# GpSimd weights the four states of a quad in one instruction of 4x768 instead of two of 2x768

## The chip, the cores and the metric

The kernel runs on the eight cores of one Trainium2 chip. Each core runs the same program on its own inputs; the time of a run is the device time of the slowest core. Three timed runs of the kernel before gave 2155.24 us in the median (2153.68 to 2158.01).

## The reference, cut to what matters

The network is a convolution and scan layer, an attention layer and a mixture of experts over 2 images of 2304 tokens and 256 channels. The change lies in the selective scan of the first layer, which runs once forward and once backward over the tokens:

```python
def selective_scan(u, delta, A, Bm, Cm, D):
    dA = jnp.exp(jnp.einsum('bdl,dn->bldn', delta, A))
    dBu = jnp.einsum('bdl,bnl,bdl->bldn', delta, Bm, u)

    def comb(c1, c2):
        a1, h1 = c1
        a2, h2 = c2
        return (a1 * a2, a2 * h1 + h2)
    _, h = jax.lax.associative_scan(comb, (dA, dBu), axis=1)
    y = jnp.einsum('bldn,bnl->bdl', h, Cm)
    return y + D[None, :, None] * u
```

There are 512 channels d and 16 states n. The state h of each channel and state is a first-order recurrence over the tokens. The output y of a channel is the sum over its 16 states of h times C, and C depends on state and token alone.

## The kernel before, in words

`scan_stage` (from line 1079) holds this. Each core scans all 512 channels of its image in both directions. A step is one direction, one of three spans of 768 tokens (`SPAN`), and one of four tiles of 128 channels: 2 x 3 x 4 = 24 steps (`STEPS`). A step has 16 items of 128x768, in four quads of four (`QUAD`). In quad m, partition 32s+c of item g holds state 4m+s of channel 32g+c of the tile, so one quad covers four states of all 128 channels. That makes 384 items and 96 quads. The text numbers the quads from 0 through the whole stage; item n belongs to quad n // 4.

For item n the engines do this, each in its own order, held together by semaphores:

- ScalarE (`make_decay`, L1291) writes the decay into one of four buffers, after scan n-4. Behind it on the same engine stand parts of other work: scaled copies for the last quad of a step (`copy`, L1470), diagonals for the first three quads (`build`, L1277), and the last column of each scanned quad (`keep_last`, L1299).
- TensorE (`make_drive`, L1246 to L1269) writes the input term of the recurrence, called the drive, into one of three pairs of PSUM banks. It waits for scan n-3. In the first three quads of a step a drive is 24 small products (L1266, 48 records in the trace), in the last quad six transposes (L1262).
- VectorE runs the scan (L1544) into slot n % 8 of `h`. From item 8 on it waits until GpSimd is done with the slot's last content (L1541), and for the drive and the decay.
- GpSimd multiplies two scanned items by the row of C (L1518), from `h` into the same slots of `hc`. It waits for both scans (L1516) and for the sum of the quad that used the slots of `hc` before (L1512).
- TensorE sums a quad over its states (`sum_quad`, L1411 to L1426, products at L1423), after waiting for all of the quad's multiplications (L1420).

Order on TensorE is written out by hand in the loop at L1446 to L1454. `LAG` is 4, so the sum of quad k stands directly behind the drive of item 4k+7, the last item of quad k+1, and directly ahead of the drive of item 4k+8:

```python
            for n in range(DRIVES, LAST + LAG):
                if n < LAST:
                    make_drive(pe, n)
...
                if n >= LAG and (n - LAG) % QUAD == QUAD - 1:
                    sum_quad((n - LAG) // QUAD)
```

In the last quad of a step `add_skip` (L1435) stands behind the drive of item 13, and in the backward direction `add_forward` (L1442) behind that of item 14. After a step's last sum the finished sums are read: by ScalarE (L1481) in the forward direction, by VectorE with the gate (`multiply_gate`, L1528) behind scan 4 of the next step in the backward one. `load_rows` (L1236) reloads rows of C on the sync queue once they have been used.

Of the kernel before, what the change touches and what calls it, by code (L numbers as in the profile page):

```python
# [27 lines left out]
DT = INNER // P  # L28
# [1043 lines left out]
QUAD = 4  # L1072
# [6 lines left out]
def scan_stage(nc, block, sems, w, xpad, u_first, consts, u_dram, delta_dram, duT_dram, bc_dram, sz_dram, ydir_dram,  # L1079
               gates):  # L1080

    with ExitStack() as room:
# [13 lines left out]
        RING = 2 * QUAD  # L1096
        DIRECTIONS = 2
        LAG = 4
        PAIR = 2

        ITEMS = QUADS * QUAD
        STEPS = [(d, r, t) for d in range(DIRECTIONS) for r in range(SPANS) for t in range(DT)]
# [133 lines left out]
        def load_rows(sp, row, m):  # L1236
            d, r = ROWS_OF[row]
            if row:

                sp.wait_ge(weighted, (ROW_ITEMS * (row - 1) + ITEMS * (DT - 1) + QUAD * (m + 1)) // PAIR)  # L1240
            for s in range(QUAD):
# [101 lines left out]
        def first_drives(pe):  # L1343
            for n in range(DRIVES):
                make_drive(pe, n)

        before = gates(Ahead(load_first, load_first_rows, clamp_rates, exponential_rates, negate_rates, build_first,
                             first_decays, make_skip, first_drives))
# [61 lines left out]
        def _(pe):  # L1410
            def sum_quad(quad):  # L1411
# [5 lines left out]
                if quad == 0:  # L1417
                    pe.wait_ge(consts_in, 32)
                    pe.wait_ge(before.turn_done, 6 * DIRECTIONS * DT)
                pe.wait_ge(weighted, QUAD // PAIR * (quad + 1))  # L1420
                for c in range(2):
# [79 lines left out]
        @block.gpsimd  # L1501
        def _(pool):
            pool.wait_ge(before.log_done, DIRECTIONS * DT)
            for n in range(0, LAST, PAIR):
                q, o = divmod(n, ITEMS)
                row, t = divmod(q, DT)
                m, g = divmod(o, QUAD)
                if t == 0 and g == 0:
                    pool.wait_ge(rows_in[m], 16 * QUAD * (row + 1))
                if n >= RING:  # L1510

                    pool.wait_ge(summed, n // QUAD - 1)  # L1512
                if n in (2, 6):

                    pool.wait_ge(before.turn_mm, 6 * DIRECTIONS * DT - (6 if n == 2 else 0))
                pool.wait_ge(scanned, n + PAIR)  # L1516
                slots = slice(n % RING, n % RING + PAIR)
                pool.tensor_tensor(hc[:, slots, :], h[:, slots, :], crep[:, m:m + 1, :].broadcast_to([P, PAIR, SPAN]),  # L1518
                                   ALU.mult).then_inc(weighted, 1)
# [1108 lines left out]
def conv_attn_hybrid_kernel(nc, x, w, out):  # L2628
# [12 lines left out]
    with ExitStack() as kept:  # L2641
        out_stored = kept.enter_context(nc.semaphore("out_stored"))
        with ExitStack() as front:
            xpad, u_first, ident, w_xp, convw, cols = (
                front.enter_context(nc.sbuf_tensor(name, shape, FP32))
                for name, shape in (("xpad", [P, DT, TOKENS + 2 * PAD]), ("u_first", [P, len(CONVS_FIRST), TOKENS]),
                                    ("front_ident", [P, P]), ("front_w_xp", [P, DT, 5 * RANK]),
                                    ("front_convw", [P, DT, TAPS]), ("front_cols", [P, 2, DT])))
            consts = (ident, w_xp, convw, cols)
            sort_stage(nc, x, w, xtok, xpad, sz, u_first, consts)  # L2650
            with ExitStack() as sems, nc.Block() as block:
                scan_stage(nc, block, sems, w, xpad, u_first, consts, u, delta, duT, bc, sz, ydir,
                           lambda ahead: gates_stage(nc, block, sems, w, xpad, u, delta, duT, bc, u_first, consts, ahead))

        own = kept.enter_context(nc.sbuf_tensor("own", [ROWS, RT, DIM], FP32))

        with nc.sbuf_tensor("vaug", [P, VALUE * (1 + HEADS * TT)], FP32, side="right") as vpadded:
            project_stage(nc, w, ydir[1], xtok, vpadded, own, qrows, kparts)

            expert_weights = [kept.enter_context(nc.sbuf_tensor(f"expert_{name}", shape, FP32))  # L2660
                              for name, shape in (("raw", [P, 2 * EXPERT_HALF]), ("high", [P, 2, 2 * EXPERT_HALF]),
                                                  ("low", [P, 2, 2 * EXPERT_HALF]))]

            ysums = kept.enter_context(nc.sbuf_tensor("ysums", [HEADS, HEAD_DIM + 1, OWN], FP32))
            attention_stage(nc, w, qrows, kparts, vpadded, ysums, expert_weights)
        ffn_stage(nc, w, ysums, own, expert_weights, gates, out, out_stored)
# [64 lines left out]
```

## Time and profile before

| what | value |
|---|---|
| median of three timed runs | 2155.24 us |
| the profiled execution, its own time | 2162.19 us |
| span of its slowest core, core 3 | 2160.1 us |
| spans of the eight cores | 2142.2 to 2160.1 us |
| mean granted TensorE clock of the cores | 0.918 to 0.932 |
| GpSimd busy in the whole span | 695.5 us (32%) |
| VectorE busy | 1774.5 us (82%) |
| TensorE busy | 1826.8 us (85%) |
| ScalarE busy | 1602.5 us (74%) |

Busy shares cover the whole span, while the scan is a third of it: 481.73 to 1184.3 us on core 3. In a timeline, a line is a run of like instructions: its start, the length of the run, the engine, line, operation and shapes, the count, and in brackets the idle time ahead of it and what ended it. Consecutive instructions overlap a little in the records (a scan's record is 1.79 us long, and the next starts 1.71 us after it), so starts are the safer measure of a rate.

### The profile page before, as it was taken

The numbers are of one execution on the slowest core, as the hardware profiler recorded it, in microseconds if no ns is written. First come the engines' busy times: TensorE is split into PE (matmuls) and PEld (weight loads), VectorE is DVE, ScalarE is ACT, GpSimd is POOL, SyncE is SP. The second block draws the span as 40 slices with busy tenths as digits, with TensorE's granted clock in tenths as the row PEclk, the third lists the DMA queues.
The fourth block names the chain that finished last, engine by engine and source line by source line (L and its number), as shares of the span: only waits on it lengthen the run. The fifth ranks groups of instructions, "written<-read, shape, count | busy, mean of one in ns | idle before, by whom it ended". The sixth has DMA issues, their size and how long they took to land. (4 is left out here: it accounts for less than half of the span.)

```text
span 2158.9 us, 73983 instructions; the slowest of 8 cores (2142.2 to 2160.1 us)
## 1 busy us (share of the span) xinstructions
PE 1826.8 (85%) x33360; PEld 1385.0 (64%) x33360; DVE 1774.5 (82%) x1722; ACT 1602.5 (74%) x2224; POOL 695.5 (32%) x218
## 2 busy tenths in 40 slices
PE   6789966338999999999998764999999999969998
PEld 4589923237777777777775642545555555549998
DVE  6877889998999999999998585878888888856675
ACT  5875568798989898889864165989999999942222
POOL 0000010008999999999998031000000000000000
PEclk8788978559999999999999986999999999979999
DMA  4000035374444435465641423000100000012220
GB/s 121 1 15 30 30 114 189 118 193 111 120 120 106 127 99 140 114 156 135 156 127 40 164 82 112 27 25 28 29 28 28 29 28 29 21 48 85 94 97 16
DMA packets 113531, 179.99 MB, mean 83 GB/s; under 512 B 18232, under 2 KB 77384, under 8 KB 110848
## 3 DMA queue, kind: packets, MB, share of 16 engines
q1 hardware_dynamic: 113216, 175.27, 28.5%
q8 instruction: 261, 4.28, 0.9%
q14 instruction: 54, 0.44, 0.1%
HBM read 121.69 MB, written 52.66 MB: 81 GB/s over the span
## 5 line engine op out<-in xcount | busy, mean ns | idle before, releaser
L1518 POOL TENSOR_TENSOR s_hc<-s_h,s_crep 128x1536 f32<-128x1536 f32 x192 | 662.4, 3487 | 235.9 <-DVE s_h L1544 234.9
L2154 ACT ACTIVATE s_probs<-s_ps 128x1536 f32<-128x1536 f32 (+1 forms) x448 | 576.3, 1492 | 24.9 <-PE s_ps L2271 24.4
L2309 PE MATMUL s_ps<-s_probs,vaug 128*6 128x288 f32 (+8 forms) x7168 | 361.4, 323 | 4.7 <-DVE s_y L2225 4.7
L1544 DVE TENSOR_TENSOR_SCAN s_h<-s_decay,front_w_xp,s_ps 128x768 f32<-128x768 f32 x192 | 335.1, 1794 | 13.2 <-PE s_ps L1266 11.4
L1266 PE MATMUL s_ps<-s_diag,xpad 128*32 128x128 f32 x7680 | 228.6, 274 | 14.1 <-issue 14.0
L1266 PEld LDWEIGHTS s_ps<-s_diag,xpad 128*32 128x32 f32 x7680 | 217.5, 111 | 32.9 <-issue 31.4
L2263 PE MATMUL s_ps<-s_q,s_k 21*128 21x288 bf16 (+8 forms) x3584 | 196.6, 242 | 47.6 <-ACT s_probs L2154 37.8
L2309 PEld LDWEIGHTS s_ps<-s_probs,vaug 128*6 128x6 f32 (+1 forms) x7168 | 149.4, 87 | 119.7 <-issue 5.7
L2263 PEld LDWEIGHTS s_ps<-s_q,s_k 21*128 21x128 bf16 x3584 | 108.2, 93 | 158.5 <-ACT s_probs L2154 100.3
L2211 DVE SCALAR_TENSOR_TENSOR s_apart<-s_apart,s_power 128x1408 f32<-128x1408 f32 x128 | 207.4, 1620 | 2.2
L1266 PE MATMUL s_ps<-u_first,xpad 128*32 128x128 f32 x6144 | 181.7, 273 | 21.7 <-issue 21.3
L1266 PEld LDWEIGHTS s_ps<-u_first,xpad 128*32 128x32 f32 x6144 | 172.6, 110 | 37.0 <-issue 35.0
L1423 PE MATMUL s_ps<-s_hc,front_w_xp 128*32 128x384 f32 x1536 | 155.1, 499 | 24.3 <-POOL s_hc L1518 20.5
L1291 ACT ACTIVATE s_decay<-s_delta,front_w_xp 128x768 f32<-128x768 f32 x144 | 134.9, 937 | 52.9 <-DVE s_h L1544 48.4
L1544 DVE TENSOR_TENSOR_SCAN s_h<-s_decay,s_ps 128x768 f32<-128x768 f32 x96 | 161.8, 1736 | 13.2 <-PE s_ps L1266 10.7
L2182 DVE TENSOR_SCALAR s_power<-s_ps 128x352 f32<-128x352 f32 x128 | 67.1, 524 | 111.3 <-PE s_ps L2286 111.3
L1291 ACT ACTIVATE s_decay<-xpad,front_w_xp 128x768 f32<-128x768 f32 x144 | 133.8, 931 | 29.6 <-DVE s_h L1544 29.0
L2535 ACT ACTIVATE s_hidden<-s_ps,s_b 128x576 f32<-128x576 f32 x64 | 47.4, 742 | 143.5 <-PE s_ps L2497 143.5
L325 PE MATMUL s_ps<-s_hat_parts,s_xn_high 128*128 128x384 f32 x432 | 120.9, 364 | 12.8 <-DVE s_hat_parts L605 12.8
L1470 ACT ACTIVATE s_scaled<-xpad 128x256 f32<-128x256 f32 x288 | 127.4, 495 | 0.4 <-PE s_ps L1262 0.3
L2271 PE MATMUL s_ps<-s_eye,s_later 32*128 32x32 bf16 x2304 | 123.4, 176 | 0.0
L1544 DVE TENSOR_TENSOR_SCAN s_h<-u_first,front_w_xp,s_ps 128x768 f32<-128x768 f32 x64 | 114.6, 1791 | 1.4 <-PE s_ps L1266 1.4
(266 smaller groups left out, 3378.2 us busy)
## 6 DMA issues: line engine op xcount, KB each, us to landing
xpad<-delta SPq DMA_DIRECT2D x48, 384.0 KB, 4.5
s_delta<-delta SPq DMA_DIRECT2D x48, 384.0 KB, 4.7
expert_raw<-in_W_dram SPq DMA_DIRECT2D x16, 1024.0 KB, 7.6
s_k<-kparts SPq DMA_DIRECT2D x128, 81.0 KB
delta<-s_big SPq DMA_DIRECT2D x8, 1152.0 KB, 4.5
duT<-xpad SPq DMA_DIRECT2D x16, 576.0 KB, 3.8
xpad<-duT SPq DMA_DIRECT2D x24, 384.0 KB, 4.5
s_crep<-bc SPq DMA_DIRECT2D x96, 96.0 KB, 3.0
```

What stands on the lines that cost most here:

```text
L325: last = nc.tensor.matmul(ps[:, 2 * (t % 2) + a, 0:SORT_COLS], lhsT.bitcast(FP32R), rhs.bitcast(FP32R), start=(k == 0 and i == 0), stop=(k ...
L1266: last = nc.tensor.matmul(drive(n)[STRIP * s:STRIP * (s + 1), k * P:(k + 1) * P], duT[:, q % 3, k, STRIP * g:STRIP * (g + 1)], diag[diag_s ...
L1291: act.activation(decay[n % DECAYS], delta[q % 2][:, o % QUAD, :], ACT.Exp, scale=rates[:, d, rate:rate + 1]).then_inc(decayed, 1)
L1423: last = nc.tensor.matmul(ps[STRIP * g:STRIP * (g + 1), c, 0:HALF], strip_sum, hc[:, quad % 2 * QUAD + g, c * HALF:(c + 1) * HALF], start= ...
L1470: act.activation(scaled[:, k, :, :, s, :], pair.rearrange("p j (g c) -> p j g c", g=QUAD), ACT.Identity, scale=tokens_b(q // DT)[:, k, n:n ...
L1518: pool.tensor_tensor(hc[:, slots, :], h[:, slots, :], crep[:, m:m + 1, :].broadcast_to([P, PAIR, SPAN]), ALU.mult).then_inc(weighted, 1)
L1544: dve.tensor_tensor_scan(h[:, n % RING, :], decay[n % DECAYS], drive(n), state, ALU.mult, ALU.add).then_inc(scanned, 1)
L2154: act.activation(probs[:, n % PROBS, 0:size, :], ps[:, at:at + size, :], ACT.Exp, scale=HEAD_DIM ** -0.5).then_inc(probs_done, 1)
L2211: ins = dve.scalar_tensor_tensor(out, out, EXP_TERMS[8 - n], x, ALU.add, ALU.mult)
L2263: last = nc.tensor.matmul(ps[:, UNIT_BANKS * (n % 2) + b, c:c + cols], k[rows, s, kt * P:(kt + 1) * P], q[rows, s, q0:q0 + cols], start=Tr ...
L2271: last = nc.tensor.matmul(ps[:, UNIT_BANKS * (n % 2) + b, c:c + PICKED], later[rows, :], eye[rows, :], start=False, stop=True)
L2309: last = nc.tensor.matmul(ps[32 * i:32 * i + rows, Y_BANK, at:at + cols], vpadded[:, first:v + VALUE], src, start=((u, j) in (EARLY[0], LA ...
```

## The change

The number of items that one GpSimd instruction takes goes from two to four, and the two waits on the transposes of the stage ahead are moved to the first and the second instruction (they were on the second and the fourth). Every count that is written with `PAIR` follows: GpSimd waits for all four scans of a quad (L1516), VectorE's wait for a free slot (L1541) and TensorE's ahead of the sum (L1420) now count quads, and so does `load_rows` (L1240).

```diff
@@ -1096,7 +1096,7 @@
         RING = 2 * QUAD
         DIRECTIONS = 2
         LAG = 4
-        PAIR = 2
+        PAIR = QUAD
@@ -1510,9 +1510,9 @@
                 if n >= RING:
 
                     pool.wait_ge(summed, n // QUAD - 1)
-                if n in (2, 6):
-
-                    pool.wait_ge(before.turn_mm, 6 * DIRECTIONS * DT - (6 if n == 2 else 0))
+                if n < RING:
+
+                    pool.wait_ge(before.turn_mm, 6 * DIRECTIONS * DT - (0 if n else 6))
                 pool.wait_ge(scanned, n + PAIR)
                 slots = slice(n % RING, n % RING + PAIR)
                 pool.tensor_tensor(hc[:, slots, :], h[:, slots, :], crep[:, m:m + 1, :].broadcast_to([P, PAIR, SPAN]),
```

## Rows read from the trace of the kernel before

**Rows 1.** The page, part 2: busy tenths and granted clock in 40 slices.
```profile
POOL 0000010008999999999998031000000000000000
PEclk8788978559999999999999986999999999979999
```
**Rows 2.** The page, part 5: out<-in, shapes, count | busy, mean ns | idle before.
```profile
L1518 POOL TENSOR_TENSOR s_hc<-s_h,s_crep 128x1536 f32<-128x1536 f32 x192 | 662.4, 3487 | 235.9 <-DVE s_h L1544 234.9
```
**Rows 3.** Busy time by engine in one stretch; last: granted clock, DMA share, GB/s.
```profile
600.00:700.00 100.00, 94.14 (x2518) 77.29 (x2513) 98.21 (x58) 91.74 (x185) 98.89 (x30) 1.00 0.45 119
```
**Rows 4.** Timeline of GpSimd, inside that stretch.
```profile
636.72 65.44 POOL L1518 TENSOR_TENSOR s_hc<-s_h,s_crep 128x1536 f32<-128x1536 f32 x19
```
**Rows 5.** Timeline of TensorE, the same stretch: a quad's sum and the drives behind it.
```profile
660.91 1.50 PE L1423 MATMUL s_ps<-s_hc,front_w_xp 128*32 128x384 f32 x16 [0.17 <-POOL s_hc L1518]
662.23 5.42 PE L1266 MATMUL s_ps<-s_diag,xpad 128*32 128x128 f32 x192
```
**Rows 6.** Timeline of VectorE, the same stretch.
```profile
663.79 5.22 DVE L1544 TENSOR_TENSOR_SCAN s_h<-s_decay,front_w_xp,s_ps 128x768 f32<-128x768 f32 x3
668.93 1.79 DVE L1544 TENSOR_TENSOR_SCAN s_h<-u_first,front_w_xp,s_ps 128x768 f32<-128x768 f32 x1
670.76 5.22 DVE L1544 TENSOR_TENSOR_SCAN s_h<-s_decay,front_w_xp,s_ps 128x768 f32<-128x768 f32 x3
```
**Rows 7.** Timeline of GpSimd: other instructions, and start and end of the scan.
```profile
0.24 0.10 POOL L2723 MEMSET const-float32-0.0<- 128x1 f32 x1 [0.24 <-issue]
...
278.42 1.04 POOL L1011 TENSOR_TENSOR s_dtap<-front_ident,front_convw 128x512 f32<-128x512 f32 x1
...
492.72 6.88 POOL L1518 TENSOR_TENSOR s_hc<-s_h,s_crep 128x1536 f32<-128x1536 f32 x2 [4.00 <-DVE s_h L1544]
...
1159.87 20.52 POOL L1518 TENSOR_TENSOR s_hc<-s_h,s_crep 128x1536 f32<-128x1536 f32 x6 [0.74 <-DVE s_h L1544]
```
**Rows 8.** Timeline of VectorE at the start and at the end of the scan.
```profile
490.82 1.75 DVE L1544 TENSOR_TENSOR_SCAN s_h<-u_first,s_ps 128x768 f32<-128x768 f32 x1 [4.06 <-PE s_ps L1266]
...
504.40 5.04 DVE L1544 TENSOR_TENSOR_SCAN s_h<-s_decay,s_ps 128x768 f32<-128x768 f32 x3 [2.53 <-PE s_ps L1266]
...
1183.30 0.96 DVE L1528 TENSOR_TENSOR xpad<-s_ps,xpad 128x768 f32<-128x768 f32 x1 [6.53 <-PE s_ps L1423]
```
**Rows 9.** Timeline of TensorE near the end: single drive, transposed drives, last sum.
```profile
1164.89 1.52 PE L1266 MATMUL s_ps<-u_first,xpad 128*32 128x128 f32 x48 [0.19 <-DVE s_h L1544]
...
1168.26 1.53 PE L1262 MATMUL s_ps<-front_ident,s_scaled 128*128 128x128 f32 x12
...
1180.44 2.79 PE L1423 MATMUL s_ps<-s_hc,front_w_xp 128*32 128x384 f32 x16 [5.28 <-POOL s_hc L1518]
```
**Rows 10.** Busy time by engine, core 3, around one pause of TensorE.
```profile
838.49:841.75 3.26, 0.01 (x1) 0.00 (x0) 1.07 (x1) 2.36 (x4) 3.26 (x2) 0.98 0.93 231
841.75:842.75 1.00, 1.00 (x20) 1.00 (x23) 0.00 (x0) 0.00 (x0) 1.00 (x1) 0.50 0.14 52
...
843.75:844.75 1.00, 1.00 (x26) 1.00 (x22) 0.80 (x1) 0.16 (x1) 0.00 (x0) 0.50 0.00 0
844.75:845.75 1.00, 1.00 (x19) 0.79 (x14) 0.45 (x1) 0.78 (x1) 0.00 (x0) 0.84 0.00 0
```
**Rows 11.** Timeline of TensorE, core 3: the first work behind two pauses.
```profile
841.75 3.36 PE L1266 MATMUL s_ps<-u_first,xpad 128*32 128x128 f32 x57 [3.26 <-issue]
...
955.73 3.70 PE L1266 MATMUL s_ps<-s_diag,xpad 128*32 128x128 f32 x128 [3.21 <-issue]
```
**Rows 12.** Timeline of TensorE, core 0.
```profile
942.65 7.34 PE L1266 MATMUL s_ps<-s_diag,xpad 128*32 128x128 f32 x192 [3.50 <-issue]
```
**Rows 13.** Busy time by engine, core 0, behind that pause.
```profile
944.65:945.65 1.00, 1.00 (x25) 1.00 (x21) 1.00 (x1) 0.00 (x0) 0.45 (x1) 0.50 0.61 235
```
**Rows 14.** Timeline of TensorE, core 2.
```profile
835.08 5.21 PE L1266 MATMUL s_ps<-u_first,xpad 128*32 128x128 f32 x128 [4.72 <-issue]
```
**Rows 15.** Timeline of TensorE, core 5: a sum behind a pause.
```profile
496.95 2.78 PE L1423 MATMUL s_ps<-s_hc,front_w_xp 128*32 128x384 f32 x15
```

## The prediction, made before the changed kernel ran

> **What bounds the kernel now.** I read four views in this order: the page's slices, to find the scan; the busy times of one stretch of it; the timelines of GpSimd, TensorE and VectorE there, to see who waits for whom within a quad; and the granted clock around TensorE's pauses. The slices show that GpSimd works almost only in the scan, and that the clock is full there [rows 1]. In 600 to 700 us GpSimd is busy 98.9 us of 100, VectorE 98.2, TensorE 94.1 [rows 3]. So two engines are full at once. GpSimd's 19 instructions run without a gap, 65.44 / 19 = 3.44 us each, 6.89 per quad [rows 4]; VectorE's four scans take 668.93 - 663.79 = 5.14 for three and 670.76 - 668.93 = 1.83 for the fourth, a little above the 1.71 between free-running ones [rows 6]. Either engine alone would need 6.85 to 6.89 us a quad.
>
> The gap of 0.12 us is the point. The sum of a quad begins at 660.91, just after GpSimd's last multiplication (TensorE had waited 0.17 us for it), the drives behind it at 662.23 [rows 5], and the scan of the next quad but one at 663.79 [rows 6]: 2.88 us from the start of the sum to that scan. So there is already a loop: scan a quad, multiply it, sum it, make the first drive of the quad two further on, scan that. It closes without loss because with pairs the first multiplication runs while the second two items are still being scanned.
>
> **The change, part by part.**
>
> Removed: 96 of 192 multiplications' starts. No row shows a multiplication of 128x3072. Two as a pair take 6.88 us [rows 7], two single ones 2 x 3.487 = 6.97 [rows 2]. From below: if an instruction has a fixed part, it is at most that of the cheapest GpSimd instruction, 0.10 us [rows 7], so 6.78. From above: 512 elements took 1.04 us [rows 7], so 1024 more cost 3.49 - 1.04 = 2.45, and 1536 more 3.67, together 7.16. I take 6.88, the nearest row. The saving alone would be at most 0.10 us in a quad; the longer end costs 0.28.
>
> Moved: GpSimd starts a quad only when its fourth item is scanned, and TensorE and VectorE get it back in one piece. Follow quad k, with its first scan at 0:
>
> - four scans end at 5.14 + 1.79 = 6.93 [rows 6];
> - GpSimd starts 0.15 later (490.82 + 1.75 to 492.72 [rows 7, 8]) and ends at 6.93 + 0.15 + 6.88 = 13.96;
> - TensorE starts the sum 0.05 later (1159.87 + 20.52 to 1180.44 [rows 7, 9]);
> - the first scan of quad k+2 follows 2.88 us on (rows above), at 16.89.
>
> The drive of item 4k+8 can't come sooner, since it stands behind the sum on TensorE (LAG is 4). For k+2 the last quad of a step, whose drives are transposes (two in 1.53 us against one in 1.52 [rows 9]), it is some 0.6 shorter. These are the odd quads (m = 3); the even chain (m = 0, 2) always pays 16.89.
>
> Two quads in 16.89 us against 2 x 6.88 = 13.76 for VectorE alone. The odd quads have their own chain of the same length, and at the start of the stage they follow the even ones at once; nothing slows them more than the even ones, so I expect pairs: eight scans without a gap (13.7 us), then VectorE idle for 3.1. In the backward direction the gate (0.96 us [rows 8]) falls into m = 1, so on the odd chain, which has that 0.6 in hand.
>
> The sum without the clock. Up to the scan at 504.40, the first of quad 2, nothing changes: GpSimd's two multiplications that start at 492.72 and end at 499.6 are those that decide it, and the new instruction, which waits for item 3 (490.82 + 1.75), starts and ends with them [rows 7, 8]. The two moved waits on transposes are passed by then (the second of them held item 6 anyway), so they cost nothing. Then 46 links of the even chain, 777 us; where a span starts a direction, scans are 0.05 shorter (three in 5.04 against 5.22), 16 links x 4 x 0.05 = 3 us less. First scan of quad 94: 504.4 + 777 - 3 = 1278.4. Behind it two quads of scans (13.78), 0.15, one multiplication 6.88, 0.05, the last sum and the wait for it, 1183.30 - 1180.44 = 2.86 [rows 8, 9]: the last gate starts at 1302.1 against 1183.30, **+119 us**.
>
> What was late before is not added: the stalls that drives cause now, such as TensorE's 3.26 us pause at 841 [rows 11], fall mostly into the new idle time of VectorE. If all of VectorE's lateness behind its own 6.88 us a quad stayed (1183.3 - 481.7 - 96 x 6.88 = 41 us, of which 16 are the start and the end, already in), it would be 25 more.
>
> Moved too: TensorE's waiting. In a pair of quads its last drive (item 4k+7) needs scan 4k+4, which ends at 6.85 + 1.79 = 8.64; 0.1 and 1.52 later it is done, at 10.25, and the sum of quad k starts at 14.0. That is a pause of 3.8 us, once per link (4.3 or 3.2 in the pairs that end with transposes, without and with `add_forward` behind them). After the pause of 3.26 us at 841.75 the granted clock was 0.50, the lower level of 1.2 GHz, and at 844.75 it was on its way back [rows 10]. The 57 products behind it took 3.36 us; at the rate of 192 in 5.42 [rows 5] they would take about 1.75. Behind 4.72 us, 128 took 5.21 [rows 14], where behind 3.21 us without a drop they took 3.70 [rows 11]; behind 3.50 us, 192 took 7.34 against 5.42 [rows 5, 12], at 0.50 [rows 13]. So a drop costs 1.5 to 1.9 us, mean 1.67, and it lies over the sum and the first drive, which are the path: a sum alone goes from 1.50 to 2.78 [rows 15]. On the eight cores together the stage has five pauses of 3.5 to 4.7 us and eight of 5.3 at its end [rows 9, 12, 14]; the clock was at 0.50 after each. Of five between 3.0 and 3.4 it fell after three [rows 11]. I take 0.85 of 46 links: 46 x 0.85 x 1.67 = **65 us**.
>
> The Trainium skill ("TensorE: Matmul & The Clock Gate", section "Why this matters for your kernels") advises against idle gaps between bursts of matmuls, since they bring the engine back to the halved clock. Read strictly, all 46 links would pay, 77 us. The 3.21 us pause above, after which the clock stayed at full rate, says that near such a length it isn't certain.
>
> GpSimd's other waits add nothing: `summed` for the slots of `hc` has come before the scans that it would need. ScalarE, busy 92 us of 100 now [rows 3], gets more time for the same work, and can fill its four decay buffers in VectorE's idle time. The reload of rows on the sync queue waits longer, up to 7 us, in one step of four, with the loads behind it (deltas, turned columns, gate); each has most of a step, over 30 us, until it is needed. If that cover failed, some 3 us in each of five row changes.
>
> 119 + 65 = 184. Against the profiled execution's 2162.2 that is 2346; it stands 7 us above the median of the runs, so for the median **2339 us**.
>
> **The rivals.**
>
> *The links are longer but the clock stays up.* If the quads space themselves evenly, each pause is about 2.2 us instead of 3.8 at every second one. For: one slow spell of the odd chain would do it. Against: nothing holds the odd chain back for good, and a late even chain pulls it along. Then only +119 to +144: 2274 to 2299, centre 2280.
>
> *Both, and more.* The clock falls also behind the shorter pauses at the odd sums, or the low spell reaches further drives; the mean gain of the chain would then be 5 us a link rather than 3.1 + 1.4. 46 x 5 = 230: 2385.
>
> *GpSimd is the bound and the merge frees it.* GpSimd has no gap at all in 65 us [rows 4], so what shortens its quad shortens the scan: 96 x up to 0.10 = 10 us, 2145. It would need the sum of quad k not to stand in the way of drive 4k+8; it decides from the point where GpSimd's end comes 2.9 us before VectorE needs the next quad but one. Against: 13.96 + 0.05 + 2.88 is well past 13.7.
>
> *The merge does nothing that can be measured:* both effects equal. Nothing in the rows makes them of one size.
>
> **How the numbers follow.** Forecast 0.62, evenly spaced with a full clock 0.25, more than both 0.08, freed GpSimd 0.03, no change 0.02. The range reaches from the low rival's lower part with a multiplication of 6.78 (2274 - 46 x 0.1 = 2269; rounded to 2266 for less than a full set of links) to the forecast with a multiplication of 7.16 (+13) and all 46 links dropping at the dearer 1.9 (+22): 2374. A measurement of this kernel tells 0.2% (4 us) from no change, so slower by more than that 0.95, within it 0.02, faster 0.03.
>
> **What would show it.** In the changed profile: GpSimd in the page at x96 with a mean of 6.8 to 7.2 us and idle ahead of it on scans, some 3 to 5 us in each pair of quads; VectorE's idle time ahead of scans, ended by drives (L1266), once per two quads and never long at the second; TensorE's sums waiting on GpSimd about 4 us at every second quad; the granted clock in the scan clearly under 1.00, at 0.50 for a spell behind each such pause, and the first sum of a pair 2.8 us long. The scan would end near 1365 us instead of 1184. The prediction is wrong if TensorE's sums don't wait, if the clock stays at 1.00 in the scan, if idle time sits at every quad alike, or if the stages behind the scan change their length.

## The result, and the profile after

The changed kernel takes 2337.43 us in the median of four runs (2336.5 to 2347.1), the kernel before 2156.62: a ratio of 1.0851, 95% interval 1.0819 to 1.0882. The forecast was 2339. The profiled execution of the changed kernel took 2336.95 us, its slowest core (core 0) has a span of 2334.9 us, 174.8 more than core 3 before. In some runs the cores of one half of the chip show a lower clock and the time is longer; ratios here and below leave such runs out, medians of some experiments hold them, so the ratios and the profiled executions are what to compare. The experiments ran on other chips than the first runs; there the kernel before took about 2166 us.

The page of the changed kernel: the clock and GpSimd in 40 slices, and GpSimd's row, which answers to [rows 1, 2].

```profile
POOL 0000100057776677777877621200000000000000
PEclk8789986589888888998998889698999999998999
...
L1518 POOL TENSOR_TENSOR s_hc<-s_h,s_crep 128x3072 f32<-128x3072 f32 x96 | 645.8, 6731 | 429.2 <-DVE s_h L1544 426.7
```

GpSimd is no busier in sum (645.8 us against 662.4), but its instructions now lie among idle time that scans end, 429 us in place of 236 (some 200 of either is the wait for the stage to begin). In the scan's slices the clock reads 8 and 9 where it read 9. Who waits for whom, from 480 to 1370 us (engine, line, releaser: us in all, times, longest):

```profile
DVE s_h L1544 <- PE s_ps L1266: 209.4, 56, 5.7
PE s_ps L1423 <- POOL s_hc L1518: 164.1, 55, 4.3
```

VectorE waits 209 us for drives. TensorE waits 164 us for GpSimd ahead of sums. The timeline of GpSimd on core 0, in the forward direction (answers to [rows 4], where 19 instructions had no gap):

```profile
668.49 13.55 POOL L1518 TENSOR_TENSOR s_hc<-s_h,s_crep 128x3072 f32<-128x3072 f32 x2 [5.72 <-DVE s_h L1544]
686.88 13.54 POOL L1518 TENSOR_TENSOR s_hc<-s_h,s_crep 128x3072 f32<-128x3072 f32 x2 [4.84 <-DVE s_h L1544]
706.12 13.55 POOL L1518 TENSOR_TENSOR s_hc<-s_h,s_crep 128x3072 f32<-128x3072 f32 x2 [5.70 <-DVE s_h L1544]
724.48 13.55 POOL L1518 TENSOR_TENSOR s_hc<-s_h,s_crep 128x3072 f32<-128x3072 f32 x2 [4.80 <-DVE s_h L1544]
743.72 13.56 POOL L1518 TENSOR_TENSOR s_hc<-s_h,s_crep 128x3072 f32<-128x3072 f32 x2 [5.69 <-DVE s_h L1544]
```

These are the forecast pairs of quads: two instructions back to back, then idle time. A link, from one such pair to the next, lasts 18.4 or 19.2 us in turn, where VectorE's eight scans need 13.7. One link in VectorE's timeline, then in TensorE's (answers to [rows 5, 6]):

```profile
711.01 1.79 DVE L1544 TENSOR_TENSOR_SCAN s_h<-u_first,front_w_xp,s_ps 128x768 f32<-128x768 f32 x1
717.41 5.23 DVE L1544 TENSOR_TENSOR_SCAN s_h<-s_decay,front_w_xp,s_ps 128x768 f32<-128x768 f32 x3 [4.61 <-PE s_ps L1266]
...
713.01 2.79 PE L1423 MATMUL s_ps<-s_hc,front_w_xp 128*32 128x384 f32 x16 [3.45 <-POOL s_hc L1518]
715.54 5.74 PE L1266 MATMUL s_ps<-s_diag,xpad 128*32 128x128 f32 x192
721.08 1.48 PE L1423 MATMUL s_ps<-s_hc,front_w_xp 128*32 128x384 f32 x16
```

GpSimd starts the even quad at 706.12, the sum starts at 713.01, 6.89 later. Behind a pause of 3.45 us the sum lasts 2.79 us, and the scan follows at 717.41, 4.40 behind the start of the sum, where it was 2.88 before. The second sum of the pair, at 721.08, is as short as ever. The granted clock around two such sums on core 0 (columns as in [rows 3]):

```profile
709.56:713.01 3.45, 0.00 (x1) 0.03 (x2) 3.24 (x2) 3.45 (x8) 3.37 (x2) 0.96 0.56 155
713.01:714.00 0.99, 0.99 (x8) 0.43 (x12) 0.00 (x0) 0.99 (x4) 0.99 (x1) 0.50 0.01 3
...
716.00:717.00 1.00, 1.00 (x42) 1.00 (x36) 0.00 (x0) 0.00 (x0) 1.00 (x1) 0.92 0.00 0
...
726.98:731.24 4.26, 0.01 (x1) 0.01 (x1) 4.18 (x3) 3.72 (x9) 4.20 (x1) 0.83 0.00 0
...
735.00:736.00 1.00, 1.00 (x28) 0.92 (x24) 0.00 (x0) 0.00 (x0) 1.00 (x1) 0.50 0.23 92
```

At the first, the clock is back at 716; at the second, behind a pause of 4.26 us, it is still 0.50 at 735 to 736, and there the scan comes 5.4 us behind the start of the sum. Hence the two lengths of a link, 1.5 and 2.4 us over 16.85.

In parts of the backward direction it looks otherwise. GpSimd again, and then the busy times of a stretch with long gaps and of this one:

```profile
1134.17 6.79 POOL L1518 TENSOR_TENSOR s_hc<-s_h,s_crep 128x3072 f32<-128x3072 f32 x1 [0.42 <-DVE s_h L1544]
1143.75 6.77 POOL L1518 TENSOR_TENSOR s_hc<-s_h,s_crep 128x3072 f32<-128x3072 f32 x1 [2.79 <-DVE s_h L1544]
1151.83 6.78 POOL L1518 TENSOR_TENSOR s_hc<-s_h,s_crep 128x3072 f32<-128x3072 f32 x1 [1.31 <-DVE s_h L1544]
1160.60 6.71 POOL L1518 TENSOR_TENSOR s_hc<-s_h,s_crep 128x3072 f32<-128x3072 f32 x1 [1.99 <-DVE s_h L1544]
...
855.80:893.50 37.70, 29.81 (x684) 23.10 (x680) 27.66 (x17) 26.53 (x55) 26.89 (x4) 0.86 0.29 76
1126.50:1177.00 50.50, 41.72 (x958) 32.65 (x959) 42.67 (x26) 38.95 (x77) 40.53 (x6) 1.00 0.38 99
```

Here every quad has a gap of its own, the clock stays at 1.00, and a link is 1160.60 - 1143.75 = 16.85 us. Both of the forecast's cases stand in one trace, one in the forward direction and one in parts of the backward.

The stage as a whole, from its first scan to its last gate, takes 701.8 us before and 878.7 after, mean of the eight cores: 177 us more. Behind the last gate nothing changed: 974.6 us to the end of the span before, 972.6 after.

### The profile page after: what moved, and what is told of

Read it like the earlier page. It is cut to its first block and busy times, and to the rows that moved or that the text cites. A ratio compares the mean times of both kernels' runs of the same rounds, so it can differ in the third digit from the quotient of the medians.

```text
span 2334.9 us, 73792 instructions; the slowest of 8 cores (2316.2 to 2334.9 us)
## 1 busy us (share of the span) xinstructions
PE 1891.1 (81%) x33360; PEld 1410.1 (60%) x33360; DVE 1775.5 (76%) x1722; ACT 1605.7 (69%) x2224; POOL 679.0 (29%) x122
## 5 line engine op out<-in xcount | busy, mean ns | idle before, releaser
L1518 POOL TENSOR_TENSOR s_hc<-s_h,s_crep 128x3072 f32<-128x3072 f32 x96 | 645.8, 6731 | 429.2 <-DVE s_h L1544 426.7
L1423 PE MATMUL s_ps<-s_hc,front_w_xp 128*32 128x384 f32 x1536 | 190.0, 622 | 164.3 <-POOL s_hc L1518 164.1
L1266 PEld LDWEIGHTS s_ps<-s_diag,xpad 128*32 128x32 f32 x7680 | 230.1, 117 | 32.8 <-issue 31.1
L1266 PE MATMUL s_ps<-s_diag,xpad 128*32 128x128 f32 x7680 | 237.7, 285 | 3.9 <-issue 3.9
L1266 PEld LDWEIGHTS s_ps<-u_first,xpad 128*32 128x32 f32 x6144 | 184.7, 117 | 25.9 <-issue 25.0
L1266 PE MATMUL s_ps<-u_first,xpad 128*32 128x128 f32 x6144 | 190.4, 286 | 5.2 <-issue 5.1
L1423 PEld LDWEIGHTS s_ps<-s_hc,front_w_xp 128*32 128x32 f32 x1536 | 53.3, 127 | 231.0 <-issue 129.4
```

Of the source, the lines that this page charges most:

```text
L1266: last = nc.tensor.matmul(drive(n)[STRIP * s:STRIP * (s + 1), k * P:(k + 1) * P], duT[:, q % 3, k, STRIP * g:STRIP * (g + 1)], diag[diag_s ...
L1423: last = nc.tensor.matmul(ps[STRIP * g:STRIP * (g + 1), c, 0:HALF], strip_sum, hc[:, quad % 2 * QUAD + g, c * HALF:(c + 1) * HALF], start= ...
```

## The experiments

**Is it the size of the instruction or the wait for the whole quad?** The kernel before, with one line changed:

```diff
-                pool.wait_ge(scanned, n + PAIR)
+                pool.wait_ge(scanned, (n // QUAD + 1) * QUAD)
```

> The kernel before, with its two instructions of 2x768 a quad kept, but each waits for all four scans of its quad. If the cost lies in the wait for the whole quad, this is as slow as the changed kernel, about 2340 us (a pair takes 6.88 us against 6.84 for one instruction, 46 links x 0.04 = 2 us more). If the size of the instruction is what costs (a long multiplication that blocks something), it is back at 2157.

The profiled execution took 2340.55 us and a second run 2369.11, beside 2160 to 2168 for most runs of the kernel before; the two-item instructions stand in the same pairs of quads, with the same gaps:

```profile
710.08 13.71 POOL L1518 TENSOR_TENSOR s_hc<-s_h,s_crep 128x1536 f32<-128x1536 f32 x4 [5.63 <-DVE s_h L1544]
728.34 13.68 POOL L1518 TENSOR_TENSOR s_hc<-s_h,s_crep 128x1536 f32<-128x1536 f32 x4 [4.55 <-DVE s_h L1544]
747.64 13.69 POOL L1518 TENSOR_TENSOR s_hc<-s_h,s_crep 128x1536 f32<-128x1536 f32 x4 [5.62 <-DVE s_h L1544]
```

From first scan to last gate the stage takes 881.2 us, mean of the eight cores, where it takes 878.7 in the changed kernel. The wait for the whole quad is enough for the whole cost; none is left for the size that could be told from the spread of the runs.

**Is it the sum ahead of the next drive?** The changed kernel with `LAG = 6`, and the kernel before with the same:

```diff
-        LAG = 4
+        LAG = 6
```

> The changed kernel with LAG 6: a quad's sum stands behind the drive of item 4k+9, so the first two drives of the next quad but one are ready before GpSimd is done. If the sum and the first drive behind it (2.9 us, 4.4 with the low clock) are what closes the loop, the link is 6.93 + 0.15 + 6.84 + 0.1 = 14.0 us against 13.8 for VectorE alone, and the time falls to 2150 to 2170 us. If the slot of h and GpSimd's late start alone were enough (VectorE waiting for GpSimd itself), it stays above 2270.

The profiled execution took 2176.72 us, a second run 2178.42. That is 11 us above the kernel before on that chip (mean 2166.8) instead of 178 to 184. The expected 2150 to 2170 went by the first chip, where the kernel before was 10 us faster; taken as a difference, the result lies inside. VectorE's timeline has the link and who ends the gap:

```profile
651.57 5.22 DVE L1544 TENSOR_TENSOR_SCAN s_h<-s_decay,front_w_xp,s_ps 128x768 f32<-128x768 f32 x3 [0.25 <-POOL s_hc L1518]
...
665.66 5.23 DVE L1544 TENSOR_TENSOR_SCAN s_h<-s_decay,front_w_xp,s_ps 128x768 f32<-128x768 f32 x3 [0.32 <-POOL s_hc L1518]
...
679.72 5.22 DVE L1544 TENSOR_TENSOR_SCAN s_h<-s_decay,front_w_xp,s_ps 128x768 f32<-128x768 f32 x3 [0.30 <-POOL s_hc L1518]
```

The link is 14.1 us (14.0 expected), and it is GpSimd itself that VectorE waits for, 0.3 us long, no longer a drive. So nearly all of the cost of the wait comes from the first drives of the quad after next standing behind the sum. Not quite all: the kernel before with LAG 6 (further below) takes 2154.3 us in the mean, so with LAG 6 the wait still costs 23 us.

**A dose in between.** The changed kernel with `LAG = 5`.

> The changed kernel with LAG 5: one drive, of item 4k+8, ahead of the sum of quad k, the second behind it. By the chain, the first scan starts 0.1 us after GpSimd's end and the second 2.9 us after it, so the link is 16.85 - 1.71 = 15.1 us, and TensorE's pause falls to some 2.0 us, short enough for the clock: 46 x (15.1 - 13.8) = 60 us over the kernel before, 1.028 of it. If the clock still fell behind each pause, 1.05 to 1.06. If the pair wait alone decides and not what stands ahead of the drives, 1.08.

Ratio 1.0225 (1.0195 to 1.0254), 50 us, for an expected 60. Two scans as the chain has them:

```profile
643.35 1.81 DVE L1544 TENSOR_TENSOR_SCAN s_h<-s_decay,front_w_xp,s_ps 128x768 f32<-128x768 f32 x1 [0.28 <-POOL s_hc L1518]
646.08 3.52 DVE L1544 TENSOR_TENSOR_SCAN s_h<-s_decay,front_w_xp,s_ps 128x768 f32<-128x768 f32 x2 [0.92 <-PE s_ps L1266]
```

The first scan comes when GpSimd is done, the second 2.73 us later, when the drive behind the sum is made. From 560 to 1200 us the clock is at 0.99 or 1.00 on every core, where the changed kernel has 0.90 to 0.92 from 560 to 1320: TensorE's pauses are shorter with LAG 5 (1.88 and 1.57 us ahead of two sums of this trace). So this dose takes away part of the chain and nearly all of the clock's share at once. LAG 4, 5 and 6 give +178 to +184, +49 and +11 us.

**The price of the clock.** In the changed kernel, products that nobody reads, ahead of TensorE's wait for GpSimd:

```diff
+                if quad % 2 == 0:
+                    for i in range(20):
+                        nc.tensor.matmul(ps[:, 0, HALF:BANK], ident[:, :], ident[:, :],
+                                         start=(m == 0), stop=(m == 0))
                 pe.wait_ge(weighted, QUAD // PAIR * (quad + 1))
```

> The changed kernel, with 20 idle products of 128x128 on TensorE ahead of the wait for GpSimd at every even quad, some 2.5 us inside its 3.8 us pause, into unused columns of a PSUM bank. If the pause drops the clock and that costs 1.4 us in each of 46 links, the clock of the scan goes back to 1.00, the sums behind the pause to 1.5 us, and the time to 2337 - 65 = 2272 us. If the clock term is not real and the chain alone is longer than worked out, 2337 or more.

Ratio 1.0835 (1.0801 to 1.0870): no gain. The clock was at 1.00 in the scan and the sums at 1.5 us, as expected, but TensorE's timeline shows that the dose was wrong:

```profile
707.93 4.73 PE L1422 MATMUL s_ps<-front_ident 128*128 128x128 f32 x40
712.59 1.50 PE L1427 MATMUL s_ps<-s_hc,front_w_xp 128*32 128x384 f32 x16
```

The 20 products are 40 records and took 4.7 us, not the 2.5 I had worked out; they ran past the end of GpSimd's work and held the sum back by about what the clock gave. So with ten:

> The changed kernel with 10 idle products at every even quad. 20 of them took 4.7 us and not 2.5, so they ran past GpSimd's end by 1.4 us and gave back what the clock gained; 10 take 2.4 us and end ahead of it. If the low clock behind the pause costs 1.4 us a link, the link is 16.9 us, the clock of the scan is 1.00 and the time is 66 us below the changed kernel's, 1.053 to 1.058 of the kernel before. If the clock costs nothing, the time stays at 1.084 of it.

Ratio 1.0637, but with an interval of 1.0518 to 1.0756. I ran it again, with the changed kernel beside it.

> The changed kernel once more, on the chip of the runs beside it: 1.085 of the kernel before. It is the base for the next run.

> Ten idle products at every even quad, as before, beside the changed kernel on one chip. The first run ended the stage 49 us earlier than the changed kernel's. If that is the price of the low clock, this is 45 to 55 us below the changed kernel again; if it was the chip, they are within 10 us.

The changed kernel gave 1.0823 (1.0767 to 1.0878), the one with ten products 1.0620 (1.0583 to 1.0656): 0.0203 x 2166 = 44 us, with the two intervals as an uncertainty of some 15. That is a smaller gain than the first expectation had (1.053 to 1.058). Over the eight cores, GpSimd's last instruction started 52 us earlier on average (1344.2 and 1292.1 us), and in the first pair of runs 49 us (1342.4 and 1293.5). One link of it, TensorE and then VectorE:

```profile
701.78 1.50 PE L1427 MATMUL s_ps<-s_hc,front_w_xp 128*32 128x384 f32 x16 [0.72 <-POOL s_hc L1522]
...
704.66 1.81 DVE L1548 TENSOR_TENSOR_SCAN s_h<-s_decay,front_w_xp,s_ps 128x768 f32<-128x768 f32 x1 [2.95 <-PE s_ps L1266]
```

Sum to scan is 2.88 us again, with TensorE busier than ever and doing nothing useful in the added time. The low clock is worth 44 to 52 us. The chain is the rest: from first scan to last gate the stage takes 829.7 and 828.4 us in the two runs with ten products, 127 us more than the 701.8 before.

**What breaks the pairs up?** The changed kernel with the backward sums read by ScalarE, without VectorE's gate.

```diff
-                if q and STEPS[q - 1][0] == 0 and o == READ_AT:
+                if q and o == READ_AT:
...
-                if q and STEPS[q - 1][0] and o == GATE_AT:
-                    multiply_gate(q - 1)
```

> The changed kernel, but in the backward direction the sums are read by ScalarE as in the forward one, without the gate (but for the last step), so VectorE does nothing but scans; the gate is left out of the output. In the changed kernel GpSimd's instructions follow in pairs up to 890 us and alone, at even distances, behind it. If VectorE's 0.93 us gate behind the first scan of an odd quad is what breaks the pairs up, they stay pairs to the end of the stage, with idle times near 4.7 and 5.7 us. If it is the second product per step (add_forward) or the transfers of the backward direction, the pattern still breaks at 890 us. The time would be within 15 us of the changed kernel's either way.

This kernel leaves the gate out of its output. Its one run took 2350.06 us, no faster though VectorE does 11 us less. GpSimd in the backward direction, on core 1 and then on core 5:

```profile
1005.08 13.45 POOL L1520 TENSOR_TENSOR s_hc<-s_h,s_crep 128x3072 f32<-128x3072 f32 x2 [4.36 <-DVE s_h L1546]
1021.54 13.52 POOL L1520 TENSOR_TENSOR s_hc<-s_h,s_crep 128x3072 f32<-128x3072 f32 x2 [3.02 <-DVE s_h L1546]
1038.13 13.41 POOL L1520 TENSOR_TENSOR s_hc<-s_h,s_crep 128x3072 f32<-128x3072 f32 x2 [3.07 <-DVE s_h L1546]
...
935.41 6.73 POOL L1520 TENSOR_TENSOR s_hc<-s_h,s_crep 128x3072 f32<-128x3072 f32 x1 [5.43 <-DVE s_h L1546]
947.66 6.75 POOL L1520 TENSOR_TENSOR s_hc<-s_h,s_crep 128x3072 f32<-128x3072 f32 x1 [5.53 <-DVE s_h L1546]
...
1150.12 13.61 POOL L1520 TENSOR_TENSOR s_hc<-s_h,s_crep 128x3072 f32<-128x3072 f32 x2 [5.72 <-DVE s_h L1546]
1168.63 13.53 POOL L1520 TENSOR_TENSOR s_hc<-s_h,s_crep 128x3072 f32<-128x3072 f32 x2 [4.90 <-DVE s_h L1546]
```

As far as one run shows, the gate is what spaces the quads. Behind the start of the backward direction there are 176 links on the eight cores. In 165 of them two quads follow with a gap of at most 0.35 us here, so they are pairs; in the changed kernel it is 62, in its second profiled run 66. Both gaps of a link are over 1.1 us, more than the gate itself takes, in 2 links here and in 35 and 32 there. Core 5, the slowest, is the exception: its pairs are broken from 935 us on and form again from 1131; what breaks them is open. The idle times are not the expected 4.7 and 5.7 us throughout; many are near 3.0, which with two multiplications of 6.82 makes a link of 16.7. And the pairs change little in the time: from 560 to 1320 us the clock is 0.89 to 0.92 on the cores here, and 0.90 to 0.92 in the changed kernel.

**Smaller instructions.** The kernel before with `PAIR = 1`.

> The kernel before with PAIR 1: four instructions of 1x768 a quad. If an instruction has a fixed part of 0.04 us (two of 1536 elements at 3.44 against one of 3072 at 6.84), a quad takes GpSimd 6.97 us in place of 6.89, and the time grows by 8 us. If the earlier start of each multiplication shortens the loop more than that, it is the same or lower. If the fixed part is nearer 0.10 us, 20 us more.

Ratio 1.0014 (0.9998 to 1.0031), 3 us, where 8 were expected, and more for a larger fixed part. The fixed part was underrated, as this row shows, but the time hardly followed:

```profile
598.87 101.99 POOL L1518 TENSOR_TENSOR s_hc<-s_h,s_crep 128x768 f32<-128x768 f32 x57
```

101.99 / 57 = 1.79 us each, 7.16 a quad. With 3.44 for two items and 6.82 from start to start for four, an instruction has a fixed part of 0.06 to 0.14 us. In 96 quads 0.28 us make 27. But GpSimd's idle time between its first and last multiplication fell from 33 to 12 us, mean of the eight cores, and took most of that back. That each multiplication starts earlier and so waits less for a late scan is a likely reason; it was not tested.

**A better kernel?** The kernel before with LAG 6 and, in a run of its own, LAG 5.

> The kernel before with LAG 6 and nothing else. If VectorE's first scan of a quad is late by 0.12 us because its drive stands behind the sum, 96 x 0.12 = 11 us go: 2145 us. If GpSimd, without a gap at 6.89 us a quad, sets the rate, nothing changes: 2156 us.

> The kernel before with LAG 6, with more rounds. If the 0.995 of the first run is real, the ratio is 0.993 to 0.997 again; LAG 5 with pairs gave no gain, so chance isn't excluded: then 0.999 to 1.001.

> The kernel before with LAG 5. One drive ahead of the sum already takes the sum out of the first scan's way: as fast as LAG 6 with pairs, 0.995 of the kernel before. If the first two scans are both held by the sum, LAG 5 gains less than half of that.

LAG 6 gave 0.9949 (0.9923 to 0.9975) and again 0.9949 (0.9928 to 0.9971), 11 us faster than the kernel before: the fastest found here. LAG 5 gave 1.0012 (0.9976 to 1.0048), against its expectation. The gain of LAG 6 does not come from where its expectation saw it, from the 0.12 us by which VectorE's first scan of a quad is late. GpSimd's timeline with LAG 6, core 4:

```profile
639.12 82.67 POOL L1518 TENSOR_TENSOR s_hc<-s_h,s_crep 128x1536 f32<-128x1536 f32 x24
```

82.67 / 24 = 3.44 us each, as in [rows 4], so GpSimd's pace sets the rate with either LAG. VectorE is a little faster, 6.82 us a quad in this stretch, and only runs ahead. What falls is GpSimd's idle time between its first and last multiplication, from 33 to 25 us in the mean of the eight cores, in both runs; the stage falls from 701.8 to 693.0. Why one drive ahead doesn't do this and two do was not tested.

## Why the prediction was right, and where it was off

- *GpSimd and VectorE both full, and "the gap of 0.12 us is the point".* Half right. Both are nearly full, but GpSimd is the one that sets the rate, at 6.88 us a quad with LAG 4 and with LAG 6. Behind the end of a quad's multiplications the next needed pair is scanned after 0.05 + 2.88 + 1.71 + 1.79 + 0.15 = 6.58 us, by the rows above, and GpSimd is busy for 6.88: an estimate of 0.3 us to spare, which the wait for four items uses up and much more. The 0.12 us cost nothing.
- *Up to the scan at 504.40 nothing changes.* Nearly: from the first scan to the first of quad 2 it is 21.0 us before and 22.2 after, in the mean. But the reason was misread. Of the two multiplications that start at 492.72 only the first belongs to quad 0; on core 3 the sum stood behind the late last products of the drive of item 7. On three cores the same stretch took 18.2 to 18.8 us before, on none less than 21.4 after.
- *One instruction of 4x768 takes 6.88 us.* Its record is 6.73 us, under my lower end of 6.78, but the next one starts 6.82 later and the sum 6.89 behind the start, 0.04 less than 6.88 + 0.05. The term was good to 2 us in all; the bound from below, taken from the cheapest instruction on the engine, was not one.
- *A link of 16.89 us, +119 us.* 16.85 in the trace where the clock is full. With the clock kept up the stage grew by 127 us, 8 more than the sum; which links are longer was not traced. The step that put the sum and the first drive of the quad after next on the path is shown by LAG 5 and 6.
- *The pauses drop the clock, +65 us.* Right in kind, wrong in size: 44 to 52 us. I took 0.85 of 46 links, 39 drops, at 1.67 us. Counted on the eight cores, 29 to 38 sums behind a pause of over 1 us lasted over 1.6 us, 33.3 on average, which makes some 1.5 us each of the 49 to 52. In the forward direction a drop cost more than I said where two were compared, 1.5 and 2.4 us in turn. The share is what failed, and only in the backward direction: some 20 of the 33 lie in the forward one. Behind pauses of 3.0 to 3.3 us the sum was long 12 times of 13 in the forward direction and 30 of 43 in the backward, where more than half of the pauses over 1.5 us were shorter still and not the 3.8 us of the forecast (counted from 560 to 900 and from 930 to 1360 us):
- *Pairs of quads through the whole stage.* Wrong for the backward direction. "Nothing slows them more than the even ones" overlooked the gate, 0.96 us on a chain that by the forecast's own figures had 0.6 in hand; with the gate left out the pairs stay on seven of eight cores, but for four links. In parts of the backward direction the quads space themselves evenly, as in the first rival, to which I had given a chance of 0.25 for the whole stage. The spacing is not the whole reason for the smaller share: without the gate 35.8 sums were long by the same count, not 39.
- *Old stalls fall mostly into the new idle time; later stages unchanged.* The later stages are (974.6 and 972.6 us behind the last gate), and the span grew by 174.8 us. Of the 25 us of stalls that might have stayed, the 8 us above may be a part; no run shows it. The end of the scan was forecast near 1365 us, and on core 0 the last gate starts at 1360.83.
- *184 in sum.* The profiled executions differ by 174.8 us, the medians by 180.8, the stage by 177. An overshoot of some 15 us in the clock's term is partly hidden by an undershoot of 8 in the chain's, and by the medians' own scatter; the closeness of 2339 to 2337 is luck in part.

The rule of the Trainium skill ("TensorE: Matmul & The Clock Gate", section "Why this matters for your kernels") on gaps between bursts held: filling the gaps brought the clock back. By its strict reading, all 46 links, the term would have been 77 us; the runs show 44 to 52, and sums behind pauses of 3.0 to 3.3 us in the backward direction that were as short as ever, 13 of 43.

## What to carry to other kernels

Before instructions are merged, follow who waits for the first half of the result: here the wait for all four items cost 8% with the next drives behind the sum, and 23 us even with two of them ahead of it. Then look at what stands behind the merged wait on an in-order engine; moving the sum two drives back took some 165 us away without touching the merge. And ask which of two nearly full engines sets the pace: here a gap in the timeline of one of them, 0.12 us in every quad, was worth nothing, as the other had none. Where a wait becomes a pause of TensorE of 2 to 4 us, price the clock too, by what the trace shows behind its other pauses.

## What was not expected of the hardware

- Behind pauses that end near 2 us the clock can fall: in the changed kernel on core 0 a pause of 1.99 us was followed by a sum of 2.76 us, and with ten filler products one of 2.02 us by 2.79 us; other pauses of that length were not. Of 24 pauses of 3.3 us or more there, 23 were followed by a long sum.
- A GpSimd instruction of 128x3072 has a record of 6.73 us, but its successor starts 6.82 later; at 128x1536 it is the other way round, 3.49 and 3.44.
- A product of 128x128 in fp32 on TensorE took 0.24 us here (20 in 4.73), twice what I took from the records, since each is two of them.
